# TensorE's loop of two retention slots in place of four, values spread two slots later, first slots later in layer norm

## What was changed

Slots do the same work on the same data. What changes:

- TensorE's loop body holds two slots. Slots 2 and 3 are written out ahead of the loop (as before), the loop makes 12 passes over slots 4 to 27, and 28 to 31 are written out behind it. The loops of DVE and ACT keep four slots.
- `xin` has two buffers; ACT loads the pair n+6 at the end of slot n in place of n+8. `vexp` has two buffers and `vpl` two.
- `v_out` makes one activation. The four that spread the values are a new function `spread_v`, which reads `vpl` in SBUF, and which ACT runs for pair n+2 in slot n, between the square root and `q_by_head`. `within` waits for it.
- Of the first slots, -4 stands one or two groups later in layer norm (behind 12 on ACT, 13 on DVE, 10 on TensorE as before), and -3 behind the whole of it, on DVE ahead of the second half of the expert choice.
- DVE no longer waits for the weights and tables ahead of its first `shift`: `projections`, `gate_out` and `first_choice` wait for what they read. `projections`, `gate_out` and `first_choice` stand one group later.

The core of the diff (left out: declarations, index arithmetic and the parts of other slots that only rename q):

```diff
@@ scalar engine
-            def v_out(m, buf):
+            def v_out(m, par):
 
                 eng.wait_ge(sem("v_projected"), m + 1)
-                eng.activation(vpl[:].rearrange("p a d -> p (a d)"), BB[:, 0:256], ACT.Copy)
+                if due(m - 1):
+                    eng.wait_ge(sem("deltas"), m - 1)
+                    eng.wait_ge(sem("v_spread"), m - 1)
+                eng.activation(vpl[:, par].rearrange("p a d -> p (a d)"), BB[:, 0:256], ACT.Copy).then_inc(sem("v_kept"), 1)
+
+            def spread_v(k, par):
+
+                eng.wait_ge(sem("v_kept"), k + 1)
+                if due(k - 1):
+                    eng.wait_ge(sem("retained"), k - 1)
                 for odd in range(2):
-                    src = BB[CH * odd:CH * odd + CH, 0:256].rearrange("p (a m r d) -> p a m r d", m=8, r=2, d=DH)
+                    src = vpl[CH * odd:CH * odd + CH, par].rearrange("p a (m r d) -> p a m r d", m=8, r=2, d=DH)
...
-                ins.then_inc(sem("v_kept"), 1)
+                ins.then_inc(sem("v_spread"), 1)
...
+                if rolled or 0 <= n + 2 < NPAIR:
+                    spread_v(n + 2, q % 2)
                 if mid:
                     q_by_head(n + 3, (q + 3) % 2)
...
-                    v_out(n + 4, q)
-                    if rolled or n + 8 < NPAIR:
-                        eng.dma_start(xin[:, q], s_all[:, ds((n + 8) * 2, 2), :].rearrange("p a d -> p (a d)")).then_inc(sem(f"xn_T_in{q}"), 16)
+                    v_out(n + 4, q % 2)
+                    if rolled or n + 6 < NPAIR:
+                        eng.dma_start(xin[:, q % 2], s_all[:, ds((n + 6) * 2, 2), :].rearrange("p a d -> p (a d)")).then_inc(sem(f"xn_T_in{q % 2}"), 16)
...
-                if n == EARLY:
-                    eng.wait_ge(sem("pads_zeroed"), 1)
+                if n == 12:
                     eng.wait_ge(sem("xn_T_kept"), 4)
                     slot(-1, 0)
-                if n == EARLY + 3:
-                    eng.wait_ge(sem("step_tables"), 16)
-                    slot(-1, 1)
...
+            slot(-1, 1)
             slot(-1, 2)
@@ vector engine
-            eng.wait_ge(sem("weights"), 112)
-            eng.wait_ge(sem("tables"), 16)
             for n in range(NLN):
...
-                if n == 7:
+                if n >= LG + 2 and n % LG == 2:
+                    gate_out(n // LG - 1)
+                if n == 8:
                     projections()
-                if n >= LG + 1 and n % LG == 1:
-                    gate_out(n // LG - 1)
-                if n == 10:
+                if n == 11:
                     first_choice(0)
                 if n == 12:
                     second_choice(0)
-                if n == EARLY:
+                if n == 13:
                     eng.wait_ge(sem("step_tables"), 16)
                     slot(-1, 0)
-                if n == EARLY + 3:
-                    slot(-1, 1)
             gate_out(NLN // LG - 1)
+            slot(-1, 1)
             first_choice(1)
@@ tensor engine, within
                 eng.wait_ge(sem("scores_masked"), 4 * (k + 1))
+                eng.wait_ge(sem("v_spread"), k + 1)
@@ tensor engine, the slots in layer norm and the loop
-                if n == EARLY - 1:
+                if n == 10:
                     eng.wait_ge(sem("projections"), 1)
-                    slot(-1, 0)
-                if n == EARLY + 2:
-                    slot(-1, 1)
+                    slot(-2, 0)
+            slot(-2, 1)
...
             def body(i):
-                for q in range(QPS):
-                    slot(i, q)
-
-            with eng.Fori(1, NPAIR // QPS - 1) as i:
+                for p in range(2):
+                    slot(i, p)
+
+            body(1)
+            with eng.Fori(2, NPAIR // 2 - 2) as i:
                 body(i)
-            body(NPAIR // QPS - 1)
+            body(NPAIR // 2 - 2)
+            body(NPAIR // 2 - 1)
```

More of the change, by code:

```diff
@@ L26 @@
 XB = 8
-EARLY = 11
 SB = 8
@@ L202, in moe_retention @@
         prob = place(2, 4, 512)
-        vexp = place(4, 4, 4, 2, 32)
+        vexp = place(2, 4, 4, 2, 32)
         qf = sb("qf", [P, 2, 2, DM])
@@ L262, in _ @@
                 ln_load(n)
-            for q in range(QPS):
-                eng.wait_ge(sem("xn_T_kept"), q // 2 + 1)
+            eng.wait_ge(sem("xn_T_kept"), 1)
+            for q in range(2):
                 eng.dma_start(xin[:, q], s_all[:, 2 * q:2 * q + 2, :].rearrange("p a d -> p (a d)")).then_inc(sem(f"xn_T_in{q}"), 16)
@@ L759, in first_choice @@
                 t = slice(h * NT // 2, (h + 1) * NT // 2)
+                eng.wait_ge(sem("tables"), 16)
                 eng.wait_ge(sem("logits_kept"), 2 * (h + 1))
@@ L938, in project_qk, with project_v @@
                 for a in range(2):
-                    ins = mm(BA[:, a * 256:(a + 1) * 256], xin[:, q, a * P:(a + 1) * P], wqk[:].rearrange("p k d -> p (k d)"), start=True, stop=True)
+                    ins = mm(BA[:, a * 256:(a + 1) * 256], xin[:, par, a * P:(a + 1) * P], wqk[:].rearrange("p k d -> p (k d)"), start=True, stop=True)
                 ins.then_inc(sem("qk_projected"), 1)
-            def project_v(q, m):
+            def project_v(par, m):
                 if due(m):
@@ L947, in project_v, with delta @@
                 for a in range(2):
-                    ins = mm(BB[:, a * DM:(a + 1) * DM], xin[:, q, a * P:(a + 1) * P], wvc[:], start=True, stop=True)
+                    ins = mm(BB[:, a * DM:(a + 1) * DM], xin[:, par, a * P:(a + 1) * P], wvc[:], start=True, stop=True)
                 ins.then_inc(sem("v_projected"), 1)
-            def delta(m, odd):
+            def delta(m, par, odd):
                 if odd:
@@ L988, in scores, with within @@
                 ins.then_inc(sem("scores"), 1)
-            def within(k, q):
+            def within(k, par):
                 if due(k):
@@ L1012, in cross @@
                         f = slice(32 * g, 32 * g + 32)
-                        ins = mm(BR[f, t], sg[f, q % 2, :, c], qk[f, q % 2, 0, t], start=False, stop=True, skip_group_check=True)
+                        ins = mm(BR[f, t], sg[f, par, :, c], qk[f, par, 0, t], start=False, stop=True, skip_group_check=True)
                 ins.then_inc(sem("retained"), 1)
@@ L1052, in slot @@
                 if front:
-                    project_v(q, n + 4)
+                    project_v(p, n + 4)
             turn_rows(0)
@@ L1071, in _ @@
             eng.wait_ge(sem("logits_kept"), NLN // LG)
-            slot(-1, 2)
+            slot(-1, 0)
             eng.wait_ge(sem("choices"), 4)
@@ L1077, in _ @@
             ins.then_inc(sem("counts"), 1)
-            slot(-1, 3)
+            slot(-1, 1)
             eng.wait_ge(sem("counts_kept"), 1)
@@ L1088, in _ @@
             eng.wait_ge(sem("rank_kept"), 1)
-            for q in range(1, QPS):
-                slot(0, q)
+            slot(0, 1)
             def body(i):
-                for q in range(QPS):
-                    slot(i, q)
-            with eng.Fori(1, NPAIR // QPS - 1) as i:
+                for p in range(2):
+                    slot(i, p)
+            body(1)
+            with eng.Fori(2, NPAIR // 2 - 2) as i:
                 body(i)
-            body(NPAIR // QPS - 1)
+            body(NPAIR // 2 - 2)
+            body(NPAIR // 2 - 1)
             eng.wait_ge(sem("s_kept"), NPAIR)
```

40 lines of the change are left out of this document (22 added, 18 removed).

## The program it belongs to

```python
xn = layernorm(x)
# retention: 16 heads of 8 features; D is a causal mask with a decay per head
Q, K, V = (einsum('bsd,hud->bshu', xn, W) for W in (WQ, WK, WV))
Q, K = xpos_rotate(Q), xpos_rotate(K)
R = einsum('bhij,bjhd->bihd', einsum('bihd,bjhd->bhij', Q, K) * D, V)
s = group_norm(R, gamma, beta, heads=16) @ WO
# mixture of 8 experts, the best 2 of each row
logits = xn @ gate_w.T + gate_b
combine = softmax over the top 2 logits, zero elsewhere
y_e = gelu(xn @ w1[e] + b1[e]) @ w2[e] + b2[e]
g = silu(sum_e combine[:, e] * y_e)
out = x + s * g
```

## Baseline

| | |
|---|---|
| median of 3 runs | 725.43 us (721.09 to 728.00) |
| the profiled execution, its own time | 726.33 us |
| its span in the trace | 724.0 us |
| mean granted TensorE clock | 0.886 |
| layer norm, until the last row group's scale | to about 63 us |
| retention, slots 0 to 31 | 88.23 to about 394 us |
| experts and last pass | 394 to 724 us |

### Its profile

The page is one execution under the profiler, slowest core; times in us unless marked ns, Lnnn a source line. Parts: engine busy times, 40 slices in busy tenths (PEclk is TensorE's granted clock), DMA queues, the critical chain, the costliest instruction groups (busy, mean ns, idle before and its releaser), DMA issues.

```text
span 724.0 us, 24376 instructions
## 1 busy us (share of the span) xinstructions
PE 567.8 (78%) x8812; PEld 489.3 (68%) x8812; DVE 436.2 (60%) x1312; ACT 328.2 (45%) x897; POOL 334.2 (46%) x367
## 2 busy tenths in 40 slices
PE   1866787777868697787886899999999999999000
PEld 0756566565657476665764799999999999999000
DVE  3763777675858767675884244555555445554467
ACT  2743554354535455344552455544455544445122
POOL 4730151777777777200000266665566655665200
PEclk9968899897989879896896899999999999999655
DMA  8400024932222222500000277777777777773598
GB/s 282 141 8 10 16 70 108 270 104 64 73 72 71 71 68 65 179 17 12 3 4 9 100 248 246 250 244 243 240 251 250 247 244 240 252 234 134 157 291 248
DMA packets 101778, 105.64 MB, mean 146 GB/s; under 512 B 13862, under 2 KB 87089, under 8 KB 101568
## 3 DMA queue, kind: packets, MB, share of 16 engines
q1 hardware_dynamic: 88960, 83.67, 36.9%
q0 software_dynamic: 8704, 17.06, 7.3%
q10 hardware_dynamic: 4032, 3.67, 1.5%
HBM read 34.16 MB, written 24.44 MB: 81 GB/s over the span
## 4 chain that ended last, share of the span: by engine, by line
PE 68%; issue 11%; ACT 6%; DVE 4%; DMA 4%; SPq 1%; POOL 1%; ACTq 0%; POOLq 0%; DVEq 0%
PE bank L1118 18%; PE bank L1127 18%; PE bank L987 6%; PE bank L1002 6%; DMA work<-y_d 3%; PE bank L939 3%; PE bank L965 3%; PE bank L1021 3%; PE bank L974 3%; ACT qz L495 2%; PE bank L1108 2%; PE bank L948 2%; PE bank L1013 1%; PE bank L1027 1%; ACT qk L489 1%
## 5 line engine op out<-in xcount | busy, mean ns | idle before, releaser
L446 POOL DMA_INDIRECT y_d<-work,yi x144 | 140.7, 977 | 218.9 <-DVE work L853 186.5
L426 POOL DMA_INDIRECT xs_d<-work,posu x128 | 125.1, 977 | 55.3 <-issue 38.7
L1127 PE MATMUL bank<-work 128*128 128x128 f32 x1152 | 141.1, 276 | 0.5 <-DVE work L847 0.5
L1118 PE MATMUL bank<-work 128*128 128x256 f32 x576 | 139.1, 385 | 2.8 <-ACT work L602 2.4
L1127 PEld LDWEIGHTS bank<-work 128*128 128x128 f32 x1152 | 135.1, 193 | 0.8 <-DVE work L847 0.7
L1118 PEld LDWEIGHTS bank<-work 128*128 128x128 f32 x576 | 105.5, 193 | 15.2 <-issue 2.7
L602 ACT ACTIVATE work<-bank,work 128x256 f32<-128x256 f32 x288 | 112.5, 480 | 0.5 <-PE bank L1118 0.4
L847 DVE TENSOR_TENSOR work<-bank,work 128x256 f32<-128x256 f32 x72 | 30.6, 424 | 132.5 <-PE bank L1127 132.5
L495 ACT ACTIVATE qz<-bank,tab 128x256 f32<-128x256 f32 x128 | 50.1, 475 | 129.5 <-PE bank L974 129.5
L595 ACT ACTIVATE work<-bank 128x256 f32<-128x256 f32 x72 | 27.6, 383 | 138.6 <-PE bank L1108 138.6
L728 DVE TENSOR_TENSOR xall<-bank,tab 128x512 f32<-128x512 f32 x128 | 78.9, 676 | 0.0
(11 more groups left out here) (139 smaller groups left out, 817.9 us busy)
## 6 DMA issues: line engine op xcount, KB each, us to landing
work<-stagef SPq DMA_DIRECT2D x72, 578.0 KB, 3.6
work<-xs_d SPq DMA_DIRECT2D x72, 132.0 KB, 3.2
xall<-in_x SPq DMA_DIRECT2D x32, 256.0 KB, 3.7
work<-y_d SPq DMA_DIRECT2D x32, 256.0 KB, 4.2
out<-work SPq DMA_DIRECT2D x16, 256.0 KB, 3.3
xin<-s_all ACTq DMA_DIRECT2D x28, 128.0 KB, 3.0
y_d<-work,yi POOLq DMA_INDIRECT x144, 2.9
tab<-tables SPq DMA_DIRECT2D x1, 2242.0 KB, 8.5
```

The source lines that it names most:

```text
L426: eng.indirect_dma_start(xs_d, bass.IndirectOffsetOnAxis(ap=posu[:, t, k:k + 1], axis=0), xn[:, t, :], None).then_inc(sem(f"rows_sent{j % ...
L446: eng.indirect_dma_start(y_d, bass.IndirectOffsetOnAxis(ap=yi[:, b, s:s + 1], axis=0), yb[:, b, s, :], None, bounds_check=TOPK * TOK - 1, ...
L1118: mm(BS[c][:, par * ET:(par + 1) * ET], wb[:, b, c * P:(c + 1) * P], xT[:, par], start=True, stop=True).then_inc(sem("layer1"), 1)
L1127: ins = mm(bank[:, s * DM:(s + 1) * DM], hT[:, par, c, s * P:(s + 1) * P], wb[:, b, W1W + c * DM:W1W + (c + 1) * DM], start=(c == 0), stop ...
```

## On the chip

Run time went down by 9.8%.

The changed kernel takes 653.6 us in the median of 4 runs (652.13 to 654.49), the kernel before 724.07 on the same chip (4 runs, 721.09 to 728.0): 0.902 of the time, 95% interval 0.897 to 0.907. The forecast was 652. The profiled execution has a span of 651.2 us against a forecast of 650.3, at a mean granted clock of 0.936 in place of 0.886. A single execution that lies over 1.5% above the fastest of its kernel is left out of that kernel's ratio; this happens in experiments 4 and 11.

What follows compares the result with a forecast made beforehand. TensorE was taken to wait for its own instructions at retention loop jumps, then run at a lower clock. Span 724.0 - 61.2 + 1.5 - 14 = 650.3 us, giving 652 us; range 641 to 662, chance 0.60.

Steps and rivals of the forecast that it cites:

- The store, the open point: TensorE's instruction store: must keep six blocks for the two-slot loop body to stay; only three were proven.
- rival 1: Retention loop: the smaller body does not stay, every jump waits; slower, 730 to 745 us, at most 765; chance 0.22.
- 22 slots at 7.29: Retention slots 6 to 27: without instruction fetches 7.29 us each, 160.4 us in place of 221.56, -61.2 us.
- rival 2: Retention: the body stays but DVE or ACT takes over, 7.9 us a slot, 665 us; chance 0.12.
- Jumps +1.5: Retention loop: 11 jumps of some 215 ns, partly hidden behind queued matmuls, add +1 to +2 us.
- Values spread later at 0: ACT in retention: the moved spreading activations fit into a gap; priced at nothing, bounds -1 and +2 us.
- xin at 0, scatter hidden: Retention: two-buffer loads land in time, costing nothing; the scatter stays hidden with some 40 us to spare.
- Layer norm -14: Layer norm ahead of retention: net -14.7 us, taken as -14; bounds -5 and -18.
- -4 (weights): Start of layer norm on DVE: dropping the wait for weights and tables is worth 4 of 5.9 us.
- -10.1 + 5 (slot -3): Layer norm: slot -3 leaves, saving DVE 10.1 us, and runs alone behind the last logits for about 5 us.
- -4.6 (slot -4): Layer norm: placed later, slot -4 no longer makes DVE wait 4.57 us for TensorE's projection, -4.6 us.
- Rival 3: Layer norm: loads of x hold it back, gaining 5 in place of 14 us; 661 to 664 us; chance 0.06.

Runs made afterwards that it cites:

- experiment 4: Kernel before plus 180 added instructions that only raise an unused semaphore early in TensorE's stream, loop of four slots; 702.6 us (688.9 to 709.7), ratio 0.961.
- experiment 11: Changed kernel with the late tables' load moved in SyncE's queue from ahead of the ninth group of x to behind the twelfth; 651.7 us, ratio 0.906.
- experiment 1: Changed kernel with TensorE's loop body of four slots again, all else as changed; 712.1 us, ratio 0.985.
- experiment 2: Kernel before plus 116 added instructions that only raise an unused semaphore, so the four-slot loop begins elsewhere in a block; 682.2 us, ratio 0.948.
- experiment 3: Changed kernel with the four-slot loop body again and 108 added instructions that only raise an unused semaphore; 669.8 us, ratio 0.927.
- experiment 9: Changed kernel with slot -4 back behind group 11 on DVE (ahead of the second choice) and ACT; 655.9 us, ratio 0.907.
- experiment 5: Changed kernel with POOL's scatter held back until the last pair of retention is done; 820.0 us.
- experiment 7: Changed kernel with DVE again waiting for weights, gate bias and tables ahead of its first shift; 655.9 us, ratio 0.906.
- experiment 8: Changed kernel with slot -3 back inside layer norm, behind group 14 on DVE and ACT and 13 on TensorE; 656.0 us, ratio 0.916.
- experiment 10: Changed kernel with slots 2 and 3 inside TensorE's loop in place of written out ahead of it; 649.8 us, ratio 0.905.

## Looking back

### Why the prediction came out

**The store, the open point: right.** Experiments 1 to 3 show eight blocks, with the block asked for ahead counted in: 8 and one ahead lose all, 7 and one ahead lose nothing. Until then eight was a choice between 4 and 8, and only three blocks were proven. Of the two rules of the Trainium skill ("Runtime: NRT & Kernel Launch", section "Instruction fetch mechanics") the one of 128 KiB, 2048 instructions for TensorE, agrees with the trace: eight blocks of 256. The one of a window of two blocks does not: a body that touches seven jumps back in 0.21 us. With it rival 1 falls. What this count leaves out is experiment 4: near the edge the ninth block comes in some passes only.

**22 slots at 7.29: missed by 5.7 us**, measured 7.55 (or by 4.2 with the jumps: forecast 160.4 + 1.5, measured 166.1). The step that failed is the reading of the one good slot as a steady rate. It had the scatter beside it (POOL 5.46 us busy) and still ran in 7.29, but DVE was busy in it only 6.63. The 0.66 us of room that I gave DVE were read from this one window; the same rows have 158.53 us of DVE in 22 slots, 7.21 each, and so next to none. The slot stood between two stops, and DVE may have done part of its work during them; that is argued from the busy times, not shown. Another good slot of the kernel before, also at a clock of 1.00 and with the scatter, had the steady rate:

```profile
181.44:189.02 7.58, 6.99 (x212) 5.64 (x211) 7.21 (x15) 4.70 (x14) 5.75 (x7) 1.00 0.22 73
```

In steady state a slot costs 7.26 to 7.32 without the scatter and 7.54 to 7.63 with it. The 160.4 of the forecast is the time of a kernel without the scatter (160.42, jumps included). Half of rival 2 is in this: another engine's work does cost time, 0.3 us a slot and not 0.6, and by slowing TensorE, not by being the bound. DVE has little room all the same: in the last good slot it is busy 7.08 of 7.26. Why some slots of the kernel before escaped the scatter's cost is not shown.

**Jumps +1.5: over-priced.** 7.32 against 7.26 is 0.06 each, 0.7 for eleven: all but 0.06 of 0.215 hides behind queued matmuls.

**Values spread later at 0: right.** 305 ns in place of 268 add 4.8 us of ACT's time over the kernel, all of it covered: slots 6 to 27 take 222.60 us with it and the loop of four, 221.56 without it, and a pass that stays 30.28 and 30.37 with it (experiment 3), 30.33 without (experiment 2). The reciprocal's waits fell by 27 us, and that shortened no slot.

**xin at 0, scatter hidden: right.** PE never waits for `xin`; the scatter ends at 274, 47 us ahead of the experts' start at 321.10.

**Layer norm -14: the sum right, its terms not.** Last logits 49.82 (forecast 48.8), slot -3 behind them 4.8 us (5), the ninth group's statistics at 20.83 (20), slot 0 -13.6. But the terms -4 (weights), -10.1 + 5 (slot -3) and -4.6 (slot -4) were taken as if each stood alone on the path, and each undone alone gives back 0.4 or less at slot 0. Slot -3 costs 5.7 ahead of the logits in the changed kernel, not 10.1, and 4.8 behind them. The 4.57 us of waiting go without moving slot -4, and the later place of `first_choice`, which by the rows of experiment 9 removes them, had no term in the forecast. That the sum came within 0.4 us was luck as far as these runs show. Rival 3 did not come: DVE waited 4.52 us for the load of x, and by the one trace of experiment 11 that cost 2.8 at slot 0.

**Slots 0 to 5 at what they cost: missed by 3.3**, which made up for most of the 22 slots. That is luck too. In six executions of kernels that differ only ahead of slot 0 or in the scatter (the changed one, experiments 5, 7, 8, 9 and 11) these slots take from 56.97 to 62.89 us, while the kernel before took 60.29. A cause for the spread was not tested; experiment 10 shows only that code met for the first time has a part in it, 5.3 us in slots 4 and 5.

### What to carry to other kernels

Count a loop's instructions on the engine that sets the pace, and where they begin: the blocks it touches, plus one, must be within the eight that TensorE kept here, or it loses all of them in each pass, at 2.6 us a slot here (56.5 us in 22 slots). A branch of 4 us instead of 0.2 and a steady stream of packets on the instruction queue are the sign of it. Price a steady loop by a stretch of several even slots, not by one slot between stops, and check the work of every engine in it against the mean of many slots. Add up terms on one chain only as a whole: what each is worth alone depends on what else is waited for at its place.

### What the runs showed that I had not expected

- Passes of the same loop can differ by 5 us within one execution (experiment 4: 30.16 and 35.62 us).
- 116 instructions that do nothing made the kernel 5% faster.
- The scatter in indirect DMAs lengthens TensorE's slots by 0.3 us in 7.3; plain transfers of the same size, at twice the DMA share, don't.
- A start of layer norm that is 5.8 us later cost 0.5 at the last logits: a wait for a load took up most of it, and TensorE was granted 1.00 in place of 0.66 at the end.
